# Row maxima of four heads and four blocks turned by one transposition instead of four, and copied to the slots from sixteen rows

### What is the reference?

```python
def attn(x, Wqa, Wqb, Wkva, Wkvb, Wo):          # x is the layer norm of the input
    q = (x @ Wqa @ Wqb).reshape(b, n, 16, 96)   # 32 plain + 64 rotary dimensions
    ckv = x @ Wkva
    compressed_kv, k_pe = ckv[..., :128], ckv[..., 128:]
    kv = (compressed_kv @ Wkvb).reshape(b, n, 16, 64)
    k_nope, v = kv[..., :32], kv[..., 32:]
    ...                                         # rope on q_pe and k_pe, then concatenated: qf, kf
    scores = einsum('bnhd,bmhd->bhnm', qf, kf) / sqrt(96)
    scores = where(tril, scores, finfo.min)
    probs = softmax(scores, axis=-1)            # subtracts each query row's maximum
    return einsum('bnhm,bmhd->bnhd', probs, v).reshape(b, n, 512) @ Wo

x = x + attn(layernorm(x), ...)
x = x + experts_by_token_id(layernorm(x))
x = x + gated_experts(layernorm(x))
```

### Which lines change?

The tile negmax gets the order head, block instead of block, head, so that its 16 columns are one transposition: PSUM then holds 16 rows (head and block) of 128 queries instead of 4 rows (head) of 512. ScalarE copies 16 x 128 instead of 4 x 512, and the DMA to the same four slots of row 96 reads 16 rows of 512 bytes instead of 4 rows of 2 KB. VectorE's reductions write to other columns. Nothing else changes.

```diff
--- before.py
+++ after.py
@@ -156,9 +156,9 @@
         KT = sb("KT", [P, 2 * GROUP, SEQ])
         V = sb("V", [P, TB, DIM])
         PT = [sb(f"PT{j}", [P, GROUP, SEQ - j * P]) for j in range(TB)]
-        negmax = sb("negmax", [P, TB, GROUP])
+        negmax = sb("negmax", [P, GROUP, TB])
         masked = sb("masked", [P, SEQ])
-        negs = sb("negs", [GROUP, SEQ])
+        negs = sb("negs", [GROUP * TB, P])
         osb = sb("osb", [P, SEQ])
         rinv = sb("rinv", [P, SEQ])
         OT_high = sb("OT_high", [P, SEQ], F32R)
@@ -455,7 +455,7 @@
                 for x, h in enumerate(heads):
                     part = MX[i % 2][:, x * w:(x + 1) * w]
                     last = v.tensor_tensor_reduce(out=part, in0=part, in1=masked[:, SEQ - w:], scale=1.0, scalar=LOWEST,
-                                                  op0=ALU.add, op1=ALU.max, accum_out=negmax[:, block_, h:h + 1])
+                                                  op0=ALU.add, op1=ALU.max, accum_out=negmax[:, h, block_:block_ + 1])
                 last.then_inc(s_nm, 1)
 
             def invert(n, t):
@@ -585,10 +585,10 @@
                 ps = tile("NEG", m)
                 if m > 0:
                     act.wait_ge(s_nr, NEG_DONE * m)
-                a.activation(negs[:, :], ps[0:GROUP, :], ACT.Copy, scale=-1.0).then_inc(s_ts, 1)
+                a.activation(negs[:, :], ps[0:GROUP * TB, 0:P], ACT.Copy, scale=-1.0).then_inc(s_ts, 1)
                 first = (m % 2) * GROUP
                 act.wait_ge(s_ts, pj.count["NEG", m])
-                act.dma_start(QT[QROW:QROW + 1, first:first + GROUP, :], negs[:, :].unsqueeze(1)).then_inc(s_nr, 16)
+                act.dma_start(QT[QROW:QROW + 1, first:first + GROUP, :], negs[:, :]).then_inc(s_nr, 16)
 
             def exps(n, f):
                 i = n * NF + f
@@ -766,9 +766,7 @@
 
                 ps = tile("NEG", m)
                 pe.wait_ge(s_nm, NF * (m + 1))
-                for i in range(TB):
-                    last = te.transpose(ps[0:GROUP, i * P:(i + 1) * P], negmax[:, i, :], ident[:, :])
-                last.then_inc(s_pj, 1)
+                te.transpose(ps[0:GROUP * TB, 0:P], negmax[:, :, :].rearrange("p h i -> p (h i)"), ident[:, :]).then_inc(s_pj, 1)
 
             def scores(n, f):
                 i = n * NF + f
```

### Where does the old version spend its time?

The page is one execution under the profiler, slowest core; times in us unless marked ns, Lnnn a source line. Parts: engine busy times, 40 slices in busy tenths (PEclk is TensorE's granted clock), DMA queues, the critical chain, the costliest instruction groups (busy, mean ns, idle before and its releaser), DMA issues. The chain is left out here.

```text
span 1102.2 us, 14495 instructions
## 1 busy us (share of the span) xinstructions
PE 961.8 (87%) x3938; PEld 515.1 (47%) x3939; DVE 476.7 (43%) x1250; ACT 314.2 (29%) x596; POOL 377.0 (34%) x353
## 2 busy tenths in 40 slices
PE   4798998899898998999279998399888999999993
PEld 2344454455445553454168887134333444444441
DVE  4556565766767664674722332463552000000000
ACT  1033232323333332333323332133111232332321
POOL 2543344455644363448400000430352223233231
PEclk9798999999999998999679999599998999999997
DMA  7732444334522254553023332352574454554542
GB/s 295 168 85 65 81 87 62 68 71 90 129 59 62 54 128 88 116 144 110 35 95 133 120 129 90 92 166 96 185 268 169 103 95 88 100 87 95 91 80 38
DMA packets 50813, 118.93 MB, mean 108 GB/s; under 512 B 6160, under 2 KB 6160, under 8 KB 48976
## 3 DMA queue, kind: packets, MB, share of 16 engines
q1 hardware_dynamic: 28336, 63.97, 24.8%
q0 software_dynamic: 11216, 29.76, 12.2%
q10 hardware_dynamic: 11216, 24.65, 6.1%
HBM read 47.18 MB, written 50.07 MB: 88 GB/s over the span
## 5 line engine op out<-in xcount | busy, mean ns | idle before, releaser
L784 PE MATMUL scoresT<-QT,KT 97*128 97x128 f32 (+3 forms) x512 | 170.5, 441 | 16.8 <-DMA QT<-negs 14.3
L603 ACT ACTIVATE PT<-scoresT 128x512 f32<-128x512 f32 (+1 forms) x176 | 98.1, 559 | 181.5 <-PE scoresT L786 171.4
L1198 PE MATMUL c_H<-w,c_xT 128*128 x312 | 143.6, 603 | 0.9 <-issue 0.2
L457 DVE CUSTOM_DVE_ANT_0 maxima<-maxima,masked 128x128 f32<-128x128 f32 (+3 forms) x256 | 121.4, 506 | 51.1 <-PE maxima L761 49.4
L1253 DVE TENSOR_TENSOR c_a<-c_H,c_sil 128x256 f32<-128x256 f32 x51 | 21.6, 424 | 224.4 <-ACT c_sil L1234 224.4
L784 PEld LDWEIGHTS scoresT<-QT,KT 97*128 97x128 f32 x512 | 86.2, 192 | 57.1 <-issue 30.4
L1198 PE MATMUL c_Y<-w,c_aT 128*128 (+1 forms) x204 | 96.2, 594 | 1.8 <-ACT c_aT L1240 0.9
L761 PE MATMUL maxima<-KT,QT 96*128 96x128 f32 (+3 forms) x256 | 90.2, 406 | 1.6 <-DVE negmax L457 1.3
L1198 PEld LDWEIGHTS c_H<-w,c_xT 128*128 128x128 f32 x312 | 56.1, 189 | 62.5 <-issue 61.5
L270 POOL TENSOR_TENSOR rot<-rot 128x512 f32<-128x512 f32 x16 | 20.3, 1270 | 167.6 <-DVE rot L438 167.6
L1624 POOL DMA_INDIRECT out<-c_y,tokens_cur x39 | 61.3, 1572 | 39.0 <-POOL tokens_cur L1620 32.6
(11 more groups left out here) (229 smaller groups left out, 1601.2 us busy)
## 6 DMA issues: line engine op xcount, KB each, us to landing
xn<-xs_c SPq DMA_DIRECT2D x39, 288.0 KB, 3.4
xs_c<-pad ACTq DMA_DIRECT2D x36, 288.0 KB, 2.5
QT<-rot SPq DMA_DIRECT2D x32, 256.0 KB, 5.0
w<-in_w SPq DMA_DIRECT2D x8, 1024.0 KB, 5.6
xn<-xs_b SPq DMA_DIRECT2D x19, 256.0 KB, 2.6
ys_b<-xn ACTq DMA_DIRECT2D x19, 256.0 KB, 2.1
xs_b<-pad ACTq DMA_DIRECT2D x18, 256.0 KB, 2.6
w<-in_w SPq DMA_DIRECT2D x9, 512.0 KB, 3.5
```

Source lines behind the costliest of these rows:

```text
L457: last = v.tensor_tensor_reduce(out=part, in0=part, in1=masked[:, SEQ - w:], scale=1.0, scalar=LOWEST, op0=ALU.add, op1=ALU.max, accum_out ...
L603: a.activation(PT[j][:, heads[0]:heads[-1] + 1, :], ST[i % 2][:, 0:len(heads) * w].rearrange("p (h q) -> p h q", q=w), ACT.Exp).then_inc(s ...
L784: te.matmul(ps[:, x * w:(x + 1) * w], KT[0:QROW + 1, slot, j * P:(j + 1) * P], QT[0:QROW + 1, slot, j * P:], start=(x == 0), stop=False)
L1198: last = self.nc.tensor.matmul(out, l, r, start=(c == 0 and n == 0), stop=(c == chunks - 1 and n == len(terms) - 1))
```

### What were the times without the change?

| | before |
|---|---|
| median of the timed runs | 1108.12 us |
| profiled execution | 1103.95 us |
| its span | 1102.2 us |
| granted TensorE clock, mean of the span | 0.945 |
| TensorE busy (PE), share of the span | 961.8 us, 87% |
| TensorE weight load busy (PEld) | 515.1 us, 47% |
| VectorE busy | 476.7 us, 43% |
| ScalarE busy | 314.2 us, 29% |
| GpSimd busy | 377.0 us, 34% |
| attention, last scores | start at 518.3 us |

### What was predicted before the run?

TensorE, nearly always busy in attention's first 524 us or so, was taken as the bound. Gains of 1.4 us in five waiting groups and 2 us in eleven others summed to 3.4 us less: 1104.7 us, range 1100.0 to 1110.0.

### What happened to the run time?

The edit cost 0.59% of the run time.

The changed kernel takes 1116.07 us, median of 15 runs (1111.37 to 1119.85), the kernel before 1109.6 us beside it (15 runs, 1104.98 to 1113.65): a ratio of 1.0059, 95% interval 1.0041 to 1.0076. It is slower, by 6.5 us or 0.59%. Its profiled execution took 1117.75 us with a span of 1116.0 us, and that of before 1103.95 us; so this pair of traces lies further apart (13.8 us) than the medians do.

What follows compares the result with a forecast made beforehand.

Steps and rivals of the forecast that it cites:

- The local durations: Side path of the maxima, once a group: one transposition needs about 0.1 us, ScalarE's copy of 128 columns 0.28 us.
- the transfer kept as it was in the sum: DMA of the maxima into the slots: keeps its 8 KB, in sixteen pieces instead of four; no term in the sum.
- The gain by the shorter chain: Five groups where TensorE waits for the landing: chain about 0.55 us shorter, 2.8 us in all, half counted, 1.4 us.
- The gain on TensorE: Eleven other groups: 0.25 us less TensorE work each, 2.8 us; weight loads waiting for GpSimd take part back, 2 us counted.
- The way to the other side: Sixteen pieces queue behind operands' packets, last lands 1.5 us later, five groups lose 7.5 us: about 1112 us; slower: chance 0.16.

### Why was the prediction wrong?

It forecast a gain of 3.4 us, 1104.7 us, from a shorter path; the kernel became 6.5 us slower (1116.07 against 1109.6 us, ratio 1.0059, 1.0041 to 1.0076), outside the range of 1100 to 1110.

**The main cause.** The transfer that brings the maxima to the slots now comes from sixteen rows and is done when sixteen completions are in, where it had four. It lands later, TensorE waits idle for just this landing in five of the sixteen groups, and behind such a wait the granted clock fell to 1.2 GHz. From the last packet of the operands' transfers to the scores it took 0.10 to 0.18 us longer than before in four of these groups and 0.48 us in the fifth. With the idle products in the changed kernel, and with a second transfer from sixteen rows in the kernel before, an engine that was just carrying a 16 KB packet of instructions held one piece back, and a wait was 1.4 us longer. In the profiled execution 17.1 us at the lower clock stretch the same work from 22.2 to 29.1 us, behind a wait of 1.59 us that had been 1.32.

Four results bear on it. Sixteen pieces of 512 bytes from four rows, with four completions, cost nothing (1102.81 against 1102.73 us). With four transpositions put back the changed kernel stayed slow (1118.37 against 1102.73 us). With idle products that keep TensorE busy in the five waits, the changed kernel came from 0.59% behind to 0.10% behind the unfilled kernel before, and to 0.21% behind the equally filled one; by these ratios about two thirds of the loss, 4.2 of 6.5 us, is the clock behind the waits. That is an estimate with wide bounds, as each of the ratios has an interval of 0.18% to either side. And the kernel before with nothing but a second transfer from sixteen rows added took 1119.52 against 1107.64 us, with waits of 19.1 instead of 14.3 us; but with a second transfer from four rows it took 1113.95 us, so a later landing is shown to be dear, and what the sixteen engines add to it is not shown apart.

**Which part was forecast well.** The local durations: ScalarE's copy was put at 0.28 us and took 0.27; one transposition was put at 0.1 us and the next product starts 0.12 us after it.

**The step that failed first: the transfer kept as it was in the sum.** The prediction said that the transfer keeps its 8 KB and only comes in more pieces, and its sum had no term for a later landing nor for TensorE's clock behind it. With sixteen rows the transfer has sixteen completions instead of four (192 more packets under 512 B, 12 for each of 16 transfers), the five waits grew from 14.3 to 15.7 us, and one fall of the clock behind them took 6.9 us more.

**The gain by the shorter chain, put at 1.4 us, was zero.** The prediction halved 2.8 us because the drain of the operands' transfers might set the landing. It sets it altogether: in group 14 the transfer was issued 0.60 instead of 1.25 us after the transposition, and the scores started 7.19 instead of 7.02 us after it. With 512 KB or 1 MB of the operands' transfers cut in both kernels, no wait for the maxima was left in either.

**The gain on TensorE, put at 2 us in the groups that don't wait, was mis-sized.** In eleven of the sixteen groups the next product starts 0.23 us earlier behind the transposition, in groups 0 and 1 0.64 and 0.33 us, and in groups 3, 7 and 11 not at all. In four of the five waiting groups the time from the transposition to TensorE's last product before the wait went only from 5.70 to 5.60 us, and that 0.1 us went into the wait; in group 13 it stayed at 5.7. In the others little arrived: from the first scores of group 5 to those of group 7, with no wait for the maxima between, the traces give 59.3 us before and 59.2 after.

**The way to the other side** was that the pieces queue behind the operands' packets and land 1.5 us late, for 1112 us. (By its own terms that would be nearer 1113.6 us: the 7.5 us lost in the waiting groups leave no room for the 1.4 us gained there.) The direction was right and the number near, the latter by luck, for the means were others: in both kernels the pieces leave at the end of the same drain, a late piece is the single one behind a packet of instructions, the five waits grew by 1.4 us and not by 7.5 in the trace, and the greater part of the price is the clock, which the prediction did not name. The Trainium skill, page "TensorE: Matmul & The Clock Gate", section "HAM oscillation — how this bites in real kernels", tells of a matmul kernel in which the wait for a DMA sends the clock down, so that the next tile starts at the lower one. The changed kernel's trace shows such a fall, at a mean granted clock of 0.71 instead of 1.00, from 1.9 us after a wait of 1.59 us. But with the transfer issued as four transfers of four rows, waits of 1.92 and 2.03 us were followed by none.

**What stays open.** Some 2 us remain between the kernels when TensorE is kept busy in the waits (1109.24 and 1107.19 us), and 2.2 us when there are no waits (1086.60 and 1084.42 us), both within overlapping intervals; whether they are real is not settled. What they may come from is seen in part: with the products the waits still add up to 5.1 us in the changed kernel's trace and 2.5 in the other's, and in both pairs the runs of the changed kernel have the lower granted clock (on average 0.9451 against 0.9485 with the products, 0.9455 against 0.9487 without the waits). Why four transpositions put back made the kernel slower still (ratio 1.0148, of 4 runs) isn't settled either; in two of its waits a packet of instructions held a piece back in the trace. What decides whether the clock falls behind a wait is open too: its length alone does not. And a second transfer from only four rows cost 0.77%, nearly as much as one from sixteen (1.00%, overlapping intervals), so a further issue and further completions weigh along with the spread, or in its place; the one trace of that kernel is of a run in which the clock didn't fall. A single transfer of the sixteen rows on four engines wasn't tried.

### What carries over to other kernels?

Where an engine waits idle for a small transfer, look at what ends the wait before shortening the chain ahead of it: if other transfers drain at that time, an earlier issue gives nothing (here 0.65 us earlier, and the scores 0.17 us later). Count the completions of such a transfer, not only its bytes; with sixteen in place of four, one piece behind a busy engine is enough to hold all of it. And price a wait on TensorE's path by the clock of the stretch behind it: here 0.27 us more of waiting went with 6.9 us more for the same work.

### What did the runs show of the hardware?

- Pieces of 512 bytes instead of 2 KB were free (ratio 0.9993) as long as four rows supplied them; the same pieces from sixteen rows needed sixteen completions.
- In the traces here a packet of 16 KB of instructions took 0.9 to 1.8 us on its DMA engine. In seven cases it held back a 512-byte piece of a transfer with sixteen completions; in six of them the piece was done 0.07 us after the packet, in the seventh 0.29 us.
- In the trace of the kernel before, the clock fell with or just behind the three waits of 3.9 us (groups 4, 8 and 12), for 3.4, 3.4 and 6.8 us, and not behind those of 1.33 and 1.32 us (groups 13 and 14). In the changed kernel it fell behind 1.59 us, for 17.1 us; with four transpositions put back not behind 1.78 us, but for 20.5 us with a wait of 2.75 us. With the transfer issued as four transfers of four rows it did not fall behind 1.92 and 2.03 us. So no length of a wait that divides the two cases comes out of these traces.
- Products that nobody reads, placed in the five waits, kept the clock at its upper level from group 13 to group 15, and the stretch took 48.5 us instead of 55.2.
